# A hybrid transformer layer on one core: load, first layer norm, weight split and banded attention in one block

**Profile.** One profiled execution on the slowest core, in us unless ns is written; L12 is line 12 of the kernel. 1 busy time (PEld: TensorE's weight loads), 2 busy tenths in 40 slices (PEclk: granted clock), 3 DMA queues, 4 the chain that ended last, 5 costly groups with the idle time before them and its releaser, 6 DMA issues. The chain is left out here.

```text
span 2074.6 us, 54992 instructions
## 1 busy us (share of the span) xinstructions
PE 1940.8 (94%) x22048; PEld 1292.0 (62%) x22048; DVE 1763.1 (85%) x2721; ACT 1239.1 (60%) x2204; POOL 1456.0 (70%) x1034
## 2 busy tenths in 40 slices
PE   1799979999969999999999999999999999899998
PEld 1466654444437777777777777777777776544444
DVE  5577768888769999999999999999999998788876
ACT  2444545666636666666666666666666665466665
POOL 3100005565619999999999999999999998256565
PEclk9899969999979999999999999999999999699999
DMA  4222237776440000000000000000000000377662
GB/s 127 69 82 75 77 74 129 151 131 119 82 138 15 9 17 10 13 13 13 14 12 15 9 17 9 13 14 13 9 9 7 8 7 2 83 138 155 142 135 51
DMA packets 95854, 114.46 MB, mean 55 GB/s; under 512 B 31760, under 2 KB 56720, under 8 KB 94864
## 3 DMA queue, kind: packets, MB, share of 16 engines
q1 hardware_dynamic: 92768, 109.16, 23.8%
q10 hardware_dynamic: 2832, 1.79, 0.3%
HBM read 93.34 MB, written 17.57 MB: 53 GB/s over the span
## 5 line engine op out<-in xcount | busy, mean ns | idle before, releaser
L972 DVE TENSOR_REDUCE head_shift<-head_score 128x64 bf16<-128x1024 f32 x512 | 624.3, 1219 | 80.1 <-PE head_score L756 68.4
L1206 POOL TENSOR_TENSOR ffn_sw<-ffn_sg,ffn_wide 128x512 f32<-128x512 f32 x256 | 324.9, 1269 | 492.1 <-ACT ffn_sg L1317 481.4
L929 ACT ACTIVATE head_ex<-head_score 128x1024 f32<-128x1024 f32 x512 | 524.5, 1024 | 183.5 <-PE head_score L778 181.8
L713 POOL TENSOR_TENSOR head_half<-head_ex 128x1024 f32<-128x1024 f32 x256 | 604.8, 2363 | 40.4 <-ACT head_ex L929 40.4
L979 DVE TENSOR_TENSOR head_ex<-head_ex,head_recp 128x1536 f32<-128x1536 f32 x256 | 446.6, 1745 | 4.3 <-ACT head_recp L901 4.3
L788 PE MATMUL head_den<-head_half,c_ident 128*128 128x128 f32 x3072 | 385.3, 275 | 2.5 <-POOL head_half L714 2.5
L788 PEld LDWEIGHTS head_den<-head_half,c_ident 128*128 128x128 f32 x3072 | 363.3, 192 | 6.0 <-POOL head_half L714 2.6
L720 POOL TENSOR_TENSOR head_ex<-head_ex,head_recip 128x512 f32<-128x512 f32 x256 | 329.0, 1285 | 20.7 <-ACT head_recip L903 13.2
L778 PE MATMUL head_score<-head_shift,c_identb 128*128 128x512 bf16 x1024 | 309.9, 384 | 18.2 <-DVE head_shift L972 12.0
L756 PE MATMUL head_score<-att_b_HB,att_b_GR 96*128 96x256 f16 x2048 | 311.0, 274 | 0.5 <-ACT head_ex L929 0.5
L771 PE MATMUL head_outp<-head_ex,att_b_vs 128*32 128x128 f32 x8192 | 276.5, 276 | 0.6 <-DVE head_ex L979 0.6
(11 more groups left out here) (244 smaller groups left out, 2534.2 us busy)
## 6 DMA issues: line engine op xcount, KB each, us to landing
ffn_wide<-pair_weights SPq DMA_DIRECT2D x256, 256.0 KB, 9.7
att_b_vs<-in_zero_f SPq DMA_DIRECT2D x2, 2176.0 KB, 10.4
a_keys<-band_parts_k SPq DMA_DIRECT2D x14, 295.5 KB, 2.5
att_a_HB<-a_keys SPq DMA_DIRECT2D x56, 73.9 KB
a_queries<-band_parts_q SPq DMA_DIRECT2D x14, 271.5 KB, 3.0
att_a_GR<-a_queries SPq DMA_DIRECT2D x14, 271.5 KB
b_queries<-head_parts_q SPq DMA_DIRECT2D x32, 96.0 KB, 1.6
att_b_HB<-b_queries SPq DMA_DIRECT2D x128, 24.0 KB
```

The source lines that it names most:

```text
L713: ch.link(pool.tensor_tensor(hf, e[:, 0:8, :], e[:, 8:16, :], ALU.add))
L929: act.activation(ex[:, kt % RING, :, h * QS:(h + 1) * QS], score[:, h, :, :].rearrange("p k (a w) -> p (k a) w", a=NH // 2), ACT.Exp, scal ...
L972: dve.tensor_reduce(shift[:, h, :], score[:, h, :, :].rearrange("p k (a w) -> p w k a", a=NH // 2), AX.XY, ALU.max, negate=True).then_inc( ...
L1206: pool.tensor_tensor(sw[:, unit % 2, :], sg[:, unit % 2, :], wide[:, k % 2, i, :], ALU.mult).then_inc(sw_ready, 1)
```

**Old kernel.**

- time, median of 3 (lowest to highest): 2076.47 us (2076.45 to 2078.59)
- the profiled execution: time, span: 2076.38 us, 2074.6 us
- granted TensorE clock, mean: 0.972
- busy: PE / DVE / ACT / POOL: 1940.8 / 1763.1 / 1239.1 / 1456.0 us
- first instruction of layer norm / first projection of the band / first scores: 20.96 / 58.37 / 70.32 us
- last scores of the band: 263.3 us

**Reference program.**

```python
x = x + attn_a(layernorm(x))   # banded attention
x = x + ffn(layernorm(x))      # 32 routed experts, 8 chosen, and a shared one
x = x + attn_b(layernorm(x))   # softmax over the heads
x = x + ffn(layernorm(x))

# attn_a: row i sees its own chunk of 10 and 25 columns to the left of i
in_chunk = (j >= chunk_start) & (j < chunk_end)
in_left = (j >= i - 25) & (j < chunk_start)
q = (x @ Wq.T + bq) * 8 ** -0.5; k = x @ Wk.T + bk; v = x @ Wv.T + bv
probs = softmax(q @ k.T + mask, axis=-1)
out = (probs @ v) @ Wo.T + bo

# layernorm
(x - mean(x)) / sqrt(var(x) + 1e-5)
```

**Modification.** The four blocks become one. x is loaded by eight DMAs, one per layer norm block. Three blocks (`EARLY`) are normed and turned before the first tile; the other five are normed by VectorE and turned by TensorE in the last tile of a group, through the bank that also serves projections and outputs. HB and GR of two of the three buffers are cleared by DMAs from a tensor of zeros in DRAM, the third by GpSimd. The weights of the second attention and the feed forward are loaded on SyncE's queue after the second group has been placed; GpSimd and ScalarE split them during the band, from tile 18 on for ScalarE. The first attention's own weights are split at the start. The bias is added to x in eight pieces. The removed functions `Weights`, `load_all`, `split_weights` and `layernorm_transposed` stand in the code above.

```diff
--- before.py
+++ after.py
...
@@ -273,7 +125,7 @@
-def banded_attention(nc, c, x, mv, bt, q_dram, k_dram):
+def banded_attention(nc, c, x, mv, bt, q_dram, k_dram, x_dram, drams):
...
@@ -281,6 +133,9 @@
     WRITES, READS = 2, 1 + GH
+    EARLY = 3
+    PIECES = ((0, 3),), ((0, 5), (5, 9), (9, 13), (13, NU))
+    SPLIT_AT = 18
     xnT, HB, GR, vw = bt.xnT, bt.HB, bt.GR, bt.vw
...
@@ -302,7 +157,45 @@
         out_ready, added, bias_added = m.sem("out_ready", "pe"), m.sem("added", "dve"), m.sem("bias_added", "pool")
+        raw_a, raw_b = m.sb("raw_a", [P, 3, P]), m.sb("raw_b", [P, 3, P])
+        raw = [m.sb(f"raw_{n}", [P, NU, P]) for n in ("gate", "up", "down")]
+        to_split = [(raw_b, c["b_parts"], ASCALE, PIECES[0])] + [(r, c[n], WSCALE, PIECES[1]) for r, n in zip(raw, ("gate_parts", "up_parts", "down_parts"))]
+        tile_stats = m.sb("tile_stats", [P, NT, 6])
+        std, rstd = m.sb("std", [P, NT]), m.sb("rstd", [P, NT])
+        xn = m.sb("xn", [P, 2, TB, E])
+        x_loaded, rest_loaded = [m.sem(f"x_loaded{k}", "sp") for k in range(EARLY)], m.sem("rest_loaded", "sp")
+        ident_loaded, a_loaded, const_loaded = m.sem("ident_loaded", "act"), m.sem("a_loaded", "act"), m.sem("const_loaded", "act")
+        out_loaded, late_loaded = m.sem("out_loaded", "sp"), m.sem("late_loaded", "sp")
+        cleared = [m.sem(f"cleared{n}", "sp") for n in range(NGRP - 1)]
+        cleared_last = m.sem("cleared_last", "pool")
+        start_chain = m.sem("start_chain", "dve")
+        var_ready, std_ready = m.sem("var_ready", "dve"), m.sem("std_ready", "act")
+        xn_ready, xturned_ready = m.sem("xn_ready", "dve"), m.sem("xturned_ready", "pe")
+        xhigh_ready, xlow_ready = m.sem("xhigh_ready", "act"), m.sem("xlow_ready", "dve")
+        a_high, a_low = m.sem("a_high", "act"), m.sem("a_low", "dve")
+        values_out, a_out_ready = m.sem("values_out", "pe"), m.sem("a_out_ready", "dve")
+        scaled, split_high, split_low = m.sem("scaled", "pool"), m.sem("split_high", "act"), m.sem("split_low", "pool")
         block = m.ctx.enter_context(nc.Block())
+        def whole(name):
+            return c[name][tuple(slice(None) for _ in SHAPES[name][0])]
+        def x_bank(k):
+            return (score[:, 0, :], score[:, 1, :], turned[:, 1, :])[k] if k < EARLY else bank_q[:, :]
+        def blocks_for(col):
+            return min(max(col - LEFT - 1, 0) // BLK + 1, NBLK)
+        def turned_before(tile):
+            return min(EARLY + tile // GT, NBLK)
+        def block_at(tile):
+            return EARLY + tile // GT if tile % GT == GT - 1 and EARLY + tile // GT < NBLK else None
...
@@ -320,9 +213,23 @@
+            def load_x(k):
+                sp.dma_start(x[:, k * TB:(k + 1) * TB, :], x_dram[k // 2, k % 2 * BLK:(k % 2 + 1) * BLK, :].rearrange("(t p) e -> p t e", p=P)).then_inc(x_loaded[k] if k < EARLY else rest_loaded, 16)
+            def clear(buf):
+                sp.dma_start(HB[:, buf, :, :].rearrange("p n c -> p (n c)"), drams["zero_f16"].partition_broadcast(KROWS)).then_inc(cleared[buf], 16)
+                sp.dma_start(GR[:, buf, :, :].rearrange("p g c -> p (g c)"), drams["zero_f16"][0:NG * QCOLS].partition_broadcast(KROWS)).then_inc(cleared[buf], 16)
+            def load_late(name):
+                sp.dma_start(whole(name), drams[name].partition_broadcast(P) if name in ROWS else drams[name]).then_inc(late_loaded, 16)
             def place(n, buf):
                 sp.wait_ge(low_ready, ONE + n * 2 + 2)
+                if n < 2:
+                    sp.wait_ge(cleared[n], ONE + 2 * 16)
+                if n == 2:
+                    sp.wait_ge(cleared_last, ONE + 2)
                 sp.dma_start(k_dram[:, :, :], parts_k[:, n % 2, :, :]).then_inc(written, 16)
...
@@ -333,15 +240,47 @@
-            for n in range(B * NGRP + 2):
+            for k in range(EARLY):
+                load_x(k)
+            clear(0)
+            for k in range(EARLY, NBLK):
+                load_x(k)
+            clear(1)
+            for name in ("a_bvc", "a_WoT"):
+                sp.dma_start(whole(name), drams[name]).then_inc(out_loaded, 16)
+            sp.dma_start(whole("a_bo"), drams["a_bo"].partition_broadcast(P)).then_inc(out_loaded, 16)
+            for n in range(2):
+                place(n, n)
+            for name in LATE:
+                load_late(name)
+            for u, name in enumerate(("b_WqT", "b_WkT", "b_WvT")):
+                sp.dma_start(raw_b[:, u:u + 1, :], drams[name]).then_inc(late_loaded, 16)
+            for r, (first, shared) in zip(raw, (("Wg", "Sg"), ("Wu", "Su"), ("Wd", "Sd"))):
+                sp.dma_start(r[:, NPAIR:NU, :], drams[shared]).then_inc(late_loaded, 16)
+                sp.dma_start(r[:, 0:NPAIR, :], drams[first]).then_inc(late_loaded, 16)
+            for n in range(2, B * NGRP + 2):
                 place(n, n % NGRP)
             m.start(pool, "pool")
-            for b in range(B):
-                xt = x[:, b * BT:(b + 1) * BT, :]
-                pool.tensor_tensor(xt, xt, c["a_out"][:, :][:, None, :].broadcast_to([P, BT, E]), ALU.add).then_inc(bias_added, 1)
+            pool.wait_ge(xn_ready, ONE + EARLY)
+            pool.memset(HB[:, NGRP - 1, :, :], 0.0).then_inc(cleared_last, 1)
+            pool.memset(GR[:, NGRP - 1, :, :], 0.0).then_inc(cleared_last, 1)
+            pool.wait_ge(a_out_ready, ONE + 1)
+            for k in range(NBLK):
+                pool.wait_ge(xn_ready, ONE + k + 1)
+                xt = x[:, k * TB:(k + 1) * TB, :]
+                pool.tensor_tensor(xt, xt, c["a_out"][:, :][:, None, :].broadcast_to([P, TB, E]), ALU.add).then_inc(bias_added, 1)
+            pool.wait_ge(late_loaded, ONE + (len(LATE) + 9) * 16)
+            for n, (src, parts, scale, pieces) in enumerate(to_split):
+                pool.tensor_scalar(src[:, :, :], src[:, :, :], scale, None, ALU.mult).then_inc(scaled, 1)
+            pool.wait_ge(scaled, ONE + len(to_split))
+            done = 0
+            for src, parts, scale, pieces in to_split:
+                done += len(pieces)
+                pool.wait_ge(split_high, ONE + done)
+                pool.tensor_tensor(parts[:, :, 1, :], src[:, :, :], parts[:, :, 0, :], ALU.subtract).then_inc(split_low, 1)
...
@@ -350,12 +289,14 @@
                 xh, xl = xnT[:, 0, bass.ds(first, cols)], xnT[:, 1, bass.ds(first, cols)]
+                pe.wait_ge(xlow_ready, ONE + blocks_for(first + cols))
                 product(pe, bank[:, 0:cols], w, u, xh, xl).then_inc(qk_ready, 1)
                 pe.wait_ge(v_done, ONE + tile)
+                pe.wait_ge(xlow_ready, ONE + blocks_for(b * S + first + (NSUB - 1) * SUBQ + KWIN))
                 for j in range(NSUB):
...
@@ -427,6 +368,7 @@
                 pe.wait_ge(low_ready, ONE + units_before(b, t))
+                pe.wait_ge(xlow_ready, ONE + turned_before(b * NQT + t))
                 pe.wait_ge(added, ONE + outs_before(b, t) - (1 if t == 0 else 0))
...
@@ -441,18 +383,40 @@
                     turn(tile)
+                    if block_at(tile) is not None:
+                        pe.wait_ge(added, ONE + outs_before(b, t + 1))
+                        pe.wait_ge(low_ready, ONE + units_before(b, t))
+                        turn_x(block_at(tile))
                     if t % GT < 2:
                         pe.wait_ge(low_ready, ONE + units_before(b, t))
+                        pe.wait_ge(xlow_ready, ONE + turned_before(tile))
                         project(b * S + (ahead + (0 if t % GT else LEFT)), KCOLS if t % GT else QCOLS, bank_q, t % GT)
+            def turn_x(k):
+                pe.wait_ge(xn_ready, ONE + k + 1)
+                for j in range(TB):
+                    last = pe.transpose(x_bank(k)[:, j * P:(j + 1) * P], xn[:, k % 2, j, :], c["ident"][:, :])
+                last.then_inc(xturned_ready, 1)
+            pe.wait_ge(ident_loaded, ONE + 16)
+            turn_x(0)
+            turn_x(1)
+            pe.wait_ge(a_low, ONE + 1)
             for g, (bank_a, bank_b) in enumerate(((bank_q, bank_v), (num, den))):
                 project(g * GT * QT, KCOLS, bank_b, 1)
+                if g == 0:
+                    turn_x(2)
+            pe.wait_ge(out_loaded, ONE + 3 * 16)
+            pe.matmul(turned[:, 0, 0:E], c["a_bvc"][:, :], c["a_WoT"][:, :], start=True, stop=True).then_inc(values_out, 1)
+            pe.wait_ge(a_out_ready, ONE + 1)
             values(0, 0, 0, turned[:, 0, :])
             pe.wait_ge(low_ready, ONE + 4)
+            pe.wait_ge(xlow_ready, ONE + EARLY)
+            pe.wait_ge(const_loaded, ONE + 4 * 16)
             pe.wait_ge(v_done, ONE + 1)
...
@@ -463,6 +427,28 @@
             m.start(act, "act")
+            act.dma_start(whole("ident"), drams["ident"]).then_inc(ident_loaded, 16)
+            for u, name in enumerate(("a_WqT", "a_WkT", "a_WvT")):
+                act.dma_start(raw_a[:, u:u + 1, :], drams[name]).then_inc(a_loaded, 16)
+            act.dma_start(whole("a_bqk"), drams["a_bqk"]).then_inc(a_loaded, 16)
```

(120 more changed lines are left out.)

**Forecast.** TensorE was taken to set the band's pace, 37.93 us busy of 40, after a start of sequential blocks. First scores minus 41 us and band plus 8 us gave net minus 33 us: 2043.5 us, range 2034 to 2055.

**Outcome.** Change in run time: -1.4%.

The changed kernel takes 2047.03 us (median of 4 runs, 2046.14 to 2048.26) against 2076.46 us before: the ratio is 0.9859, with a 95% interval of 0.9847 to 0.9872, 29 us or 1.4% less. The two traces give the same: the span falls from 2074.6 to 2044.3 us, by 30.3.

A forecast was written before the change was run, and what follows sets the result against it.

The forecast's parts named there:

- The way: Ahead of the band: waits between blocks, five of eight norm blocks and late weight splits go; first scores minus 41 us.
- The prediction's 1 us for these splits: In the band: splits of late weights on GpSimd beside VectorE cost 1 us.
- The start: Everything before the band's first scores: they come at about 29.5 us, minus 41 us.
- both chains: Before first scores: first group written and gathered by 27 us; output constants, then VectorE's statistics, by 28 to 31 us.
- 17 us: Start: 2.1 MB of x and 3.0 MB of zeros ahead of the output constants, at 293 GB/s.
- 8.3 us for the first group's write and gather: Start: writing and gathering takes 8.3 us, as from 62.06 to 70.32 before, so ends at 27 us.
- the 18 us predicted: Start: two blocks normalised, turned and split by about 15 us and projected by 18, before the group's write.
- the second chain: Start: output constants behind x and zeros, 17 us, then VectorE's 20 tile statistics, 5.3 us, before first values.
- 28 to 31: Start: time in us given for the end of the chain of output constants and VectorE's statistics.
- plus 8 us: In the band: turned blocks 5 us, late weights 2 to 3 us, splits on GpSimd 1 us, together plus 8 us.
- Turned blocks: In the band: five blocks, 20 TensorE transposes 2.7 us; with handovers over the shared PSUM bank 5 us.
- Late loads: In the band: 3.6 MB ahead of the third group's write; ScalarE's high part in tile 3 waits 2 to 3 us.

**Why the prediction was right, and which of its steps were off.**

**The way, right.** The main cause of the 29 us is that the band's first scores start at 35.75 us instead of 70.32, 34.6 us sooner, and that the band then takes only 5.2 us more (198.2 instead of 193.0 us). Put back one by one: with the five later norm blocks turned ahead of the band the first scores came at 48.73 us, with the later weights loaded and split ahead of it at 50.20, with both at 59.13. So 23.4 of the 34.6 us come from what is moved into the band, and the remaining 11.2 from one block instead of four, with x and weights loaded in pieces and two of three buffers cleared by DMA; these were not taken apart. In time, both put back leave a ratio to before of 0.9945 (11 us), and the whole change has 0.9859 (29 us).

**Why it is cheap in the band.** TensorE sets the pace there, and the prediction put the moved work mostly on the idle time of VectorE, ScalarE and GpSimd. That holds: the distances of tiles 17 to 34, in which the later weights are split, are those of before to 0.01 us. The prediction's 1 us for these splits was not needed.

**The start, the step that missed.** The prediction had the first scores at about 29.5 us; they came 6.25 us later. It named both chains rightly, the group's write and gather, and the output constants with VectorE's statistics behind them, but sized their transfers wrongly. For the constants it took 17 us, 5.1 MB at the 293 GB/s of the kernel before; TensorE had them at 27.28, 10.3 us later. The first 27 us moved 6.21 MB at 230 GB/s, with full DMA engines from 8 us on: ScalarE's constants and the group's own write go through the same engines, and the mix is slower. With the zeros left to GpSimd the full engines moved 298 GB/s from 4 to 11 us, against 238 and 250 with them. The transfers of zeros have packets of 12.6 KB, which took 0.88 us each, 14.4 GB/s on an engine and 230 on sixteen (12608 / 878 ns, from the trace's packets). And it took 8.3 us for the first group's write and gather, as on the quiet queue of before; behind the zeros they took 12.8 (20.37 to 33.20 us), and 8.0 in a kernel without zeros (26.57 to 34.60). The write was also issued 2.4 us later than the 18 us predicted; the prediction has no wait for the small bias of queries and keys, for which ScalarE stood 4.85 us, until 14.71. With the constants moved ahead the first values were placed 4.1 us sooner, but the write alone took 12.8 us, so the first scores did not come sooner, but at 36.45 us. Order alone did not help; that fewer bytes would was not shown, since the kernel without the zeros lost 9.4 us on VectorE.

**Luck in the start.** For the second chain the prediction names 17 us and 5.3 us of statistics. That is 22.3, and yet it says 28 to 31: six to nine us stand in it without a term. They covered most of what the transfer took more. Measured behind the constants were 8.5 us until the first scores (27.28 to 35.75), 5.4 of them statistics with their sums. The miss of 6.25 us is so small because of that surplus, and the time of 2047.03 us lies close to the predicted 2043.5 also because the band gave back less than was taken for it.

**The band, right in sum and not in its parts.** Predicted were plus 8 us; 5.2 were measured.
- Turned blocks: 5 us predicted (2.7 us of TensorE and handovers). Beside a kernel with no block turned and nothing loaded late in the band, each turned block lengthens its pair of tiles by 0.80 to 0.96 us, 4.5 us in all (the first pair taken from the kernel that loads the weights later). Half of it lies in the tile after the turn, to which only VectorE's low part of 0.68 us was added, ahead of the divisions that TensorE waits for; the other half in the tile that has the four transposes (0.6 us).
- Late loads: 2 to 3 us predicted, by a wait of ScalarE in tile 3 for the third group's write. That wait does not exist: the buffer is free once the second group is written, and the trace shows no such idle time. Tiles 2 and 3 do lose 1.25 us while the weights load, as TensorE twice stands still inside a run of score matmuls whose inputs are there, and lose it no more when the loads come later; then the tiles there lose 3.5 us. In the kernel whose buffers GpSimd clears the same loads ran beside tiles 1 and 2 and cost nothing. So the size was near by luck: the cost has another cause, which is suggested (late instructions for TensorE) and not shown, and ran from 0 to 3.5 us over the kernels.
- Not in the sum: tile 0 is 0.54 us shorter. TensorE runs most of it at its lower level in both kernels. Before, the granted clock was 0.50, which is 1.2 GHz, from 66 to 78 us, and 1.00 from 80. For the changed kernel the profile prints 1.00 there, but its first sixteen score matmuls take 1.05 us, as long as the 1.04 before at 0.50. The next sixteen, 7.7 us later before and 7.55 after, tell the levels apart:

```profile
78.05 0.99 PE L378 MATMUL band_score<-att_a_HB,att_a_GR 96*32 96x256 f16 x16
```

```profile
43.30 0.63 PE L319 MATMUL band_score<-att_a_HB,att_a_GR 96*32 96x256 f16 x16
```

So the fast level comes within tile 0 in the changed kernel and about at its end before. Why was not tried.

**After the band.** The span shrinks by 30.3 us, the start and the band explain 29.4. The last 0.9 us comes in the second feed forward: up to the last maximum of the second attention (1749.2 and 1720.0 us) the gap is 29.2 us. In the same 40 us of the program, some 20 us later, the granted clock is 0.64 before and 0.68 after (the first number behind POOL's); why the lower level ended sooner was not tried. The four runs of the changed kernel differ by 2.1 us among themselves, so this 0.9 us of one execution each need not come from the change.

```profile
1770.00:1810.00 40.00, 35.16 (x152) 24.48 (x152) 30.21 (x106) 18.94 (x38) 7.92 (x7) 0.64 0.50 104
```

```profile
1741.00:1781.00 40.00, 34.81 (x156) 24.14 (x157) 31.25 (x108) 19.08 (x38) 8.84 (x7) 0.68 0.58 105
```

So the sum of minus 33 us came out as minus 30.3 in the two profiled executions, and minus 29 in the medians: 6.25 us less at the start, 2.8 us less given back, and 0.9 us at the end.

**What to carry to other kernels.**

Where a stage runs ahead of a loop that is bound by one engine, move its parts into the loop by asking which engines idle there: work of 23 us left the start here for 5 us in the loop. Price the start by the bytes that all queues have to move and by the rate of those very packets, not by the rate of another mix, and do not expect much from reordering a full queue. Clearing a tensor had its price either way here: by DMA it filled the queue that the first real transfers needed (a write of 8.2 us and not 3.4), by GpSimd it stopped VectorE for 9.4 us. And read the clock from the length of equal instructions too, where the profile prints 1.00 at the start of a kernel.

**What the runs showed of the hardware.**

- GpSimd's memset of 96x6304 float16 (5.35 us) held back VectorE's `tensor_scalar` on float32 in SBUF until it was over, even one that needs 0.17 us: 3.52 us instead. A bias addition by GpSimd (1.27 us) stretched four normalisations from 1.10 to 1.68 us. The Trainium skill, "SBUF — State Buffer", section "Who interferes with whom", names `tensor_scalar` among the operations of VectorE that can take the ports shared with GpSimd; the trace agrees. VectorE's batch statistics were not stretched beside the same additions: 20 took 3.96 us, 198 ns each, and 12 with GpSimd idle 2.35 us, 196 ns each.
- While 3.0 MB of weights were loaded in 9 us, TensorE stood still for 2.44 us with all its inputs ready, and a 16 KB block of instructions came 4 to 5 us later than the others do. Other kernels had breaks of 0.51 and 0.84 us, of 1.24 us, or none beside the same loads. That the late block is the cause was not shown.
- Full DMA engines moved 238 and 250 GB/s with x in 512-byte packets and zeros in 12.6 KB packets, 298 GB/s with x and constants and no zeros, and 334 GB/s with the later weights, mostly in 8 KB packets.
